# Causal self attention in a decoder kernel: earlier slots for the stack transfers, outputs normalised in column form by GpSimd, and four output transfers instead of sixteen

**Profiler page.** One profiled execution on the slowest core, in us unless ns is written; L12 is line 12 of the kernel. 1 busy time (PEld: TensorE's weight loads), 2 busy tenths in 40 slices (PEclk: granted clock), 3 DMA queues, 4 the chain that ended last, 5 costly groups with the idle time before them and its releaser, 6 DMA issues. The chain is left out here.

```text
span 1417.9 us, 25834 instructions
## 1 busy us (share of the span) xinstructions
PE 1099.8 (78%) x9186; PEld 740.3 (52%) x9273; DVE 839.3 (59%) x2161; ACT 661.8 (47%) x1480; POOL 478.4 (34%) x632
## 2 busy tenths in 40 slices
PE   2389999996589999639999992566777889894774
PEld 2157767774245555316666661444545556662343
DVE  7566666662466565285666663555556665654575
ACT  1146666663134444437778771343343444442221
POOL 0377777781424221051112123333233343321000
PEclk9889999998699999858999995787788999997877
DMA  3400000001322111130000003344334232210001
GB/s 98 76 2 2 1 0 0 0 2 31 44 26 43 27 27 22 31 89 1 0 0 0 0 1 56 38 43 35 34 35 40 43 51 35 38 25 1 0 0 30
DMA packets 65142, 36.38 MB, mean 26 GB/s; under 512 B 31073, under 2 KB 59672, under 8 KB 64920
## 3 DMA queue, kind: packets, MB, share of 16 engines
q1 hardware_dynamic: 56912, 25.03, 10.9%
q0 software_dynamic: 6912, 9.52, 5.4%
q10 hardware_dynamic: 1224, 0.59, 0.1%
HBM read 12.43 MB, written 1.05 MB: 10 GB/s over the span
## 5 line engine op out<-in xcount | busy, mean ns | idle before, releaser
L1101 DVE TENSOR_REDUCE self_peak<-self_scores_max 128x2 f32<-128x512 f32 (+1 forms) x192 | 129.7, 686 | 63.9 <-PE self_scores_max L1215 61.8
L1032 ACT ACTIVATE self_probs<-self_scores_exp 128x1024 f32<-128x1024 f32 (+1 forms) x128 | 103.7, 810 | 105.7 <-PE self_scores_exp L1246 105.5
L1596 DVE TENSOR_TENSOR moe_h_low<-moe_h,moe_h_high 128x512 fp32r<-128x512 f32 x128 | 88.2, 689 | 75.4 <-ACT moe_h_high L1584 74.9
L510 POOL TENSOR_TENSOR seg_swapped<-seg_swapped,table 128x256 f32<-128x256 f32 x128 | 99.8, 780 | 63.9 <-DVE seg_swapped L616 63.9
L558 ACT ACTIVATE seg_probs<-seg_scores,seg_neg_peak 128x80 f32<-128x80 f32 x256 | 80.2, 326 | 81.6 <-DVE seg_neg_peak L619 81.6
L1101 DVE TENSOR_REDUCE cross_peak<-cross_scores_max 128x2 f32<-128x512 f32 x128 | 84.9, 686 | 46.5 <-PE cross_scores_max L1215 45.5
L1581 ACT ACTIVATE moe_h<-moe_h,b 128x512 f32<-128x512 f32 x128 | 84.7, 662 | 38.1 <-PE moe_h L1628 32.8
L1032 ACT ACTIVATE cross_probs<-cross_scores_exp 128x1024 f32<-128x1024 f32 x64 | 65.3, 1023 | 64.6 <-PE cross_scores_exp L1235 62.8
L664 PE MATMUL seg_proj<-seg_xs,seg_w_qkv 128*128 128x256 f32 x256 | 89.1, 434 | 6.6 <-ACT seg_xs L542 5.1
L1573 POOL TENSOR_TENSOR moe_acc<-moe_scaled,moe_acc 128x512 f32<-128x512 f32 x28 | 36.0, 1286 | 144.3 <-DVE moe_scaled L1606 144.3
L1246 PE MATMUL self_scores_exp<-q_stack,k_stack 128*128 128x128 bf16 x768 | 74.4, 226 | 5.7 <-issue 5.6
(11 more groups left out here) (400 smaller groups left out, 2813.7 us busy)
## 6 DMA issues: line engine op xcount, KB each, us to landing
moe_raw<-in_L_ffn_W SPq DMA_DIRECT2D x16, 256.0 KB, 3.1
q_stack<-cross_part SPq DMA_DIRECT2D x48, 64.0 KB
k_stack<-cross_part POOLq DMA_DIRECT2D x48, 64.0 KB, 3.9
self_q_stage<-self_part SPq DMA_DIRECT2D x48, 64.0 KB
self_k_stage<-self_part POOLq DMA_DIRECT2D x48, 64.0 KB, 6.2
q_stack<-self_part SPq DMA_DIRECT2D x48, 64.0 KB
k_stack<-self_part POOLq DMA_DIRECT2D x48, 64.0 KB, 4.2
self_yT<-self_oT SPq DMA_DIRECT2D x128, 8.0 KB
```

The source lines that it names most:

```text
L510: pool.tensor_tensor(swapped[:, r, :], swapped[:, r, :], chip["seg_sin"], ALU.mult).then_inc(sin_ready, 1)
L1032: act.activation(probs[:, n % RING, 0:cols], p2[n % 2][:, 0:cols], ACT.Exp, scale=w["scale"]).then_inc(exp_done, 1)
L1101: dve.reduce_max(peak[:, b, qh, h:h + nh], p1[n % 2][:].rearrange("p (h k) -> p h k", h=nh), AX.X)\
L1596: dve.tensor_tensor(h_part[1][:, s % RING, :], h_ps[s % RING][:], h_part[0][:, s % RING, :], ALU.subtract).then_inc(h_low, 1)
```

**Starting point.**

| what | value |
|---|---|
| median of 3 runs | 1424.98 us |
| profiled execution, its time | 1419.66 us |
| profiled execution, its span | 1417.9 us |
| mean granted clock of TensorE | 0.899 |
| TensorE busy | 1099.8 us, 78% |
| VectorE busy | 839.3 us, 59% |
| ScalarE busy | 661.8 us, 47% |
| GpSimd busy | 478.4 us, 34% |

**Task.**

```python
def _L1_attn_ref(inputs, qkv_kernel, qkv_bias):       # H = 16 heads
    b, s, e = inputs.shape                            # 8, 256, 128
    hidden, heads = (e, H)
    qkv = jnp.einsum('bse,ef->bsf', inputs, qkv_kernel) + qkv_bias
    qkv_heads = qkv.reshape(b, heads, s, -1)
    q, k, v = jnp.split(qkv_heads, 3, axis=-1)
    scale = 1.0 / np.sqrt(2.0 * hidden)
    qk = jnp.einsum('bhse,bhte->bhst', q, k) * scale
    mask = jnp.triu(jnp.full((s, s), -jnp.inf, dtype=jnp.float32), k=1)
    attn = jax.nn.softmax(qk + mask, axis=-1)
    out = jnp.einsum('bhst,bhte->bhse', attn, v).reshape(b, s, e)
    return out
...
    x = x + _L1_attn_ref(_layernorm(x, axis=-1), L1_attn_qkv_kernel, L1_attn_qkv_bias)
    x = x + _L1_xattn_ref(_layernorm(x, axis=-1), ctx_1024, ctx_1024, pos_S2, ...)
    x = x + _L1_ffn_ref(_layernorm(x, axis=-1), ...)
```

**Patch.** The self steps start five slots earlier (layer norm, transposition, projections, parts, stack transfers), the v transposition comes at slot -22 instead of -24, and the copies out of the stage at -23, -22, -20 and -18 instead of -25 to -22. The stage has two buffers instead of one. The heads of an exp/pv unit are taken with a stride of 4, so that 32 partitions of the drained columns hold neighbouring heads. "norm" of a self step no longer transposes: one matmul with a selection matrix spreads each head's sum over its 32 partitions, VectorE takes the reciprocal of the whole 128x512 bank, and GpSimd multiplies four 128x256 pieces per step ("scale"). The transposition "oT" and its ScalarE copy go away, four transfers of 32 KB replace sixteen of 8 KB, and "y" comes at slot 27 instead of 30.

```diff
+        lead = 5 if own_kv else 0
+        put(-43 - lead, 2, "stats")
+        put(-42 - lead, 2, "xn")
+        put(-40 - lead, 4, "xT")
+        put(-34 - lead, 7, "stack")
         if own_kv:
-            for n, slot in enumerate((-37, -36, -33)):
+            for n, slot in enumerate((-43, -42, -39)):
                 put(slot, 4, "proj", n)
...
-            put(-33, 7, "stack_k")
-            put(-32, 7, "v_flat")
-            put(-27, 5, "v_halves")
-            put(-24, 2, "v_rows")
-            for n in range(MOVES):
-                put(-25 + n, 5, "move", n)
-            put(30, 4, "y")
+            put(-39, 7, "stack_k")
+            put(-38, 7, "v_flat")
+            put(-28, 5, "v_halves")
+            put(-22, 8, "v_rows")
+            for n, slot in enumerate((-23, -22, -20, -18)):
+                put(slot, 5, "move", n)
+            put(27, 4, "y")
...
+        if own_kv:
+            put(11, 5, "scale", 0)
+            put(19, 5, "scale", 1)
...
+    def head_of(s, h0, i):
+        return 4 * i + h0 // 4 if is_own(s) else h0 + i
...
-            stage = {k: sb(k + "_stage", [48, HEADS * SEQ], BF16) for k in "qk"}
+            stages = sb("stages", [128, 2, HEADS * SEQ], BF16)
+            stage = {"q": stages[0:48], "k": stages[64:112]}
...
                     elif what == "oT" and own_kv:
-                        sp.wait_ge(misc_free, m(2))
-                        for h in range(HEADS):
-                            sp.dma_start(yT[:, b, 16 * h:16 * h + 16], oT[8 * h:8 * h + 8, b, :]).then_inc(y_in[b], 16)
+                        sp.wait_ge(scaled, after(s, 4, 4))
+                        if s >= TURN:
+                            sp.wait_ge(misc_full, use_of[s - TURN, "y", 0] + 1)
+                        for i in range(4):
+                            sp.dma_start(yT[:, b, 64 * i:64 * i + 64], o_heads[32 * i:32 * i + 8, s % 2, :, :, :]).then_inc(y_in[b], 16)
...
+                    elif what == "scale":
+                        pool.wait_ge(inv_ready, after(s, 2, n + 1))
+                        if n == 0 and s >= 2:
+                            pool.wait_ge(y_in[(s - 2) % TURN], after_turn(s - 2, Y_DMAS, Y_DMAS))
+                        for g in range(2):
+                            of = [t[:, n, 256 * g:256 * g + 256].rearrange("p (q j r) -> p q j r", q=2, j=16) for t in (o_cols, inv_cols)]
+                            pool.tensor_tensor(o_heads[:, r, :, 2 * n + g, :].rearrange("p j (q r) -> p q j r", q=2), *of, ALU.mult)\
+                                .then_inc(scaled, 1)
...
+                    elif what == "norm" and own_kv:          # VectorE
+                        dve.wait_ge(misc_full, m(1))
+                        if s > 0:
+                            dve.wait_ge(scaled, after(s - 1, 4, 2 * n + 2))
+                        dve.reciprocal(inv_cols[:, n, :], misc[:]).then_inc(inv_ready, 1)
+                        dve.wait_ge(inv_ready, after(s, 2, n + 1))
+                        dve.sem_inc(misc_free, 1)
...
+                    elif what == "norm" and own_kv:          # TensorE
+                        pe.wait_ge(pv_free, after(s, 2, n + 2))
+                        mm(misc[:], chip["sum_pick"], o_cols[:, n, :], start=True, stop=True).then_inc(misc_full, 1)
```

More of the change, by code:

```diff
@@ L35 @@
 for _name, _cols in (("ident", 128), ("seg_cos", 256), ("seg_sin", 256), ("cos", 256), ("sin", 256),
-                     ("earlier", EXPERTS * EXPERTS), ("inv_freq", 1), ("rot_sign", 1),
+                     ("earlier", EXPERTS * EXPERTS), ("inv_freq", 1), ("rot_sign", 1), ("sum_pick", 128),
                      ("tri_q", 128), ("tri_k", 128), ("head_tri_q", 128), ("head_tri_k", 128), ("seg_mask", A_KEYS)):
@@ L65, in shape_constants @@
     put("rot_sign", sign)
+    put("sum_pick", p[:, None] == 32 * (p[None, :] // 32) + 8)
     put("tri_q", np.where(p[None, :] > p[:, None], HIDDEN_SCORE, 0))
@@ L754, in schedule @@
             put(-21 + u * 13 // NMAX, 3, "max", u)
-        put(-43, 2, "stats")
-        put(-42, 2, "xn")
+        lead = 5 if own_kv else 0
[3 more added lines that the diff above has]
+        put(-34 - lead, 7, "stack")
         if own_kv:
-            for n, slot in enumerate((-37, -36, -33)):
+            for n, slot in enumerate((-43, -42, -39)):
                 put(slot, 4, "proj", n)
-            for n, (hi, mid) in enumerate(((-36, -35), (-35, -34))):
+            for n, (hi, mid) in enumerate(((-42, -41), (-41, -40))):
                 put(hi, 5, "hi", n)
                 put(mid, 6, "mid", n)
-            put(-33, 7, "stack_k")
-            put(-32, 7, "v_flat")
-            put(-27, 5, "v_halves")
-            put(-24, 2, "v_rows")
-            for n in range(MOVES):
-                put(-25 + n, 5, "move", n)
-            put(30, 4, "y")
+            put(-39, 7, "stack_k")
[5 more added lines that the diff above has]
+            put(27, 4, "y")
         else:
@@ L779, in schedule @@
             put(22, 4, "y")
-        put(-40, 4, "xT")
-        put(-34, 7, "stack")
         put(-8, 4, "parts")
@@ L794, in attention_group @@
     for _, _, step, _, what, n in order:
-        if what in USES:
+        if what in USES and not (what == "oT" and STEP_LAYER[-step] == "self"):
             use_of[-step, what, n] = len(use_of)
@@ L858, in attention_group @@
             yT = sb("yT", [128, TURN, SEQ])
+            inv_cols = sb("inv_cols", [128, 2, 512])
+            o_heads = sb("o_heads", [128, 2, 16, 4, 16])
         if any_ctx:
@@ L888, in attention_group @@
         y_in = [sem(f"y_in{p}") for p in range(TURN)]
-        Y_DMAS = 16 * HEADS
+        scaled = sem("scaled")
+        Y_DMAS = 16 * 4
         def heads_of(stack, p, h, lo, n):
@@ L904, in do @@
                     if what == "stack":
-                        if own_kv and s > 0:
-                            sp.wait_ge(moved, after(s, 2 * MOVES, 0))
+                        if own_kv and s >= 2:
+                            sp.wait_ge(moved, after(s - 1, 2 * MOVES, 0))
                         if not own_kv and s >= TURN:
@@ L916, in do @@
                                 sp.wait_ge(lo_ready, after(s, 2, 1))
-                            q_rows = (stage["q"][8 * i:8 * i + 8, :] if own_kv else q_stack[8 * i:8 * i + 8, b, :, :])
+                            q_rows = (stage["q"][8 * i:8 * i + 8, s % 2, :] if own_kv else q_stack[8 * i:8 * i + 8, b, :, :])
                             sp.dma_start(q_rows, part[:, s % 2, c, 0, :]).then_inc(q_in[b], 16)
@@ L952, in do @@
                     elif what == "stack_k":
-                        if own_kv and s > 0:
-                            pool.wait_ge(moved, after(s, 2 * MOVES, 0))
+                        if own_kv and s >= 2:
+                            pool.wait_ge(moved, after(s - 1, 2 * MOVES, 0))
                         if not own_kv and s >= TURN:
@@ L962, in do @@
                         for i, (c, d) in enumerate(PAIRS):
-                            k_rows = (stage["k"][8 * i:8 * i + 8, :] if own_kv else k_stack[8 * i:8 * i + 8, b, :, :])
+                            k_rows = (stage["k"][8 * i:8 * i + 8, r, :] if own_kv else k_stack[8 * i:8 * i + 8, b, :, :])
                             pool.dma_start(k_rows, part[:, r, d, 1, :]).then_inc(k_in[b], 16)
+                    elif what == "scale":
[6 more added lines that the diff above has]
+                                .then_inc(scaled, 1)
                     elif what == "v_halves":
@@ L1035, in do @@
                         act.wait_ge(probs_free, after(s, NEXP, (n + 1) * HALF + RING))
+                        if s > 0 and is_own(s - 1):
+                            act.wait_ge(scaled, after(s - 1, 4, 2 * n + 2))
                         act.activation(o_cols[:, n, :], pv[:], ACT.Copy).then_inc(pv_free, 1)
-                    elif what == "oT":
+                    elif what == "oT" and not own_kv:
                         act.wait_ge(misc_full, m(1))
[L1039 to L1045, removed]
+                        act.activation(oT[:, b, :], misc[:, 0:SEQ], ACT.Copy).then_inc(misc_free, 1)
                 run(do)
@@ L1110, in do @@
                             dve.tensor_copy(stack[0:48, b, h0:h0 + 8, 128 * half:128 * half + 128].rearrange("p h (j r e) -> p h j r e", j=16, e=2),
-                                            stage[k][:].rearrange("p (j q r h e) -> p q h j r e", j=16, q=2, r=4, h=HEADS)[:, half, h0:h0 + 8])\
+                                            stage[k][:, r, :].rearrange("p (j q r h e) -> p q h j r e", j=16, q=2, r=4, h=HEADS)[:, half, h0:h0 + 8])\
                                .then_inc(moved, 1)
@@ L1156, in do @@
                     w = chip[STEP_LAYER[s]]
-                    if what in USES:
+                    if (s, what, n) in use_of:
                         pe.wait_ge(misc_free, m(1))
@@ L1243, in do @@
                                 for i in range(per_bank):
-                                    h = h0 + i0 + i
```

(5 more changed lines are left out.)

**Estimate beforehand.** The prediction took TensorE in the self steps to be bound by waits for the reordered v. Saving 27.8 - 21.8 = 6.0 us per step over seven to eight steps, about 44 us, gave 1425 - 44 = 1381 us, range 1366 to 1402.

**Effect.** The edit cost 3.4% of the run time.

The changed kernel takes 1474.95 us (median of 4 runs, 1470.83 to 1479.80) against 1423.87 us (4 runs) before. The ratio is 1.0343 with a 95% interval of 1.0319 to 1.0368. The forecast was 1381 us, so both the direction and the size are wrong.

A forecast was written before the change was run, and what follows sets the result against it.

The forecast's parts named there:

- replace small VectorE operations of about equal cost: On VectorE in the self steps: the new reciprocals cost about as much as the small operations they replace.
- VectorE's load in the prediction: VectorE becomes the next limit at 15.8 us per self step, so a step can't fall much under 20 us.
- The wait for v: In the self steps TensorE stands still 51.6 us in seven waits for the reordered v, 7.4 us per step.
- should land near the 21 to 22 us of a cross step: A self step falls from 27.8 to 21.8 us, 6.0 us less over seven to eight steps, about 44 us.
- GpSimd's multiplications: Four added multiplications of perhaps 0.7 us, off the path on an engine busy 9.5 of 30 us.
- fewer output transfers help v: Fewer, larger output transfers shorten the queue that v and k share; no size given.
- the other side: Wait moves to "y" behind GpSimd multiplications and transfers, with costlier reciprocals: 7 us per step stay, about 1430 us; slower 0.04.
- The other half: Full-width reciprocals cost VectorE more than assumed, part of the case at about 1430 us; slower 0.04.

**Why the prediction was wrong.**

**Main cause: the full-width reciprocals.** The change replaced four small reciprocals per self step (128x8, 0.18 us each) by two over 128x512, and each of these takes 3.36 us. With a copy in the place of each reciprocal (0.69 us) and nothing else altered the kernel took 1413.9 us instead of 1475.0: the reciprocals cost 61 us. All the rest of the change together is a gain, about 13 us against the kernel before, which took 1427.1 us when timed beside it (ratio 0.9913).

**The step that failed first** is the sentence that the reciprocals "replace small VectorE operations of about equal cost". Old and new differ by 6.7 against 1.6 us per step (four reciprocals of 0.18 us and four multiplications of 0.22 us before), 5.1 us per step or 41 us in all. "About equal cost" would have wanted 0.8 us for each full-width reciprocal, about what a maximum over 512 columns takes (0.69 us); it measures 3.36 us, 6.6 ns per column against 1.3. VectorE's load in the prediction, 15.8 us per self step, became 169.4 / 8 = 21.2 us. The trace of the kernel before shows the old operations, and a wider reciprocal in a later stage (busy us, mean ns | idle before):

```profile
L1129 DVE RECIPROCAL self_inv_sum<-self_misc 128x8 f32<-128x8 f32 x64 | 8.8, 180 | 60.1 <-PE self_misc L1276 60.1
L1134 DVE TENSOR_TENSOR self_o<-self_misc,self_inv_sum 128x64 f32<-128x64 f32 x64 | 11.4, 220 | 1.1
...
L1789 DVE RECIPROCAL ter_inv<-ter_size 128x16 f32<-128x16 f32 x1 | 0.3, 253 | 0.0
```

From 8 to 16 columns a reciprocal takes 73 ns more, some 9 ns per column. By that slope 512 columns take 4.8 us, an estimate too high but of the right kind. The Trainium skill, in "VectorE: DVE Perf Modes", section "First, the fixed hardware budget", says that a reciprocal runs as a hardware iterative divide with a repeat count of 8. The traces agree in so far as the reciprocal is the slower one, 3355 ns against 689 ns for a copy of the same 128x512 operands, a factor of 4.9; they don't show how it is computed.

**VectorE's extra 43 us became 61 us of kernel time.** Against the kernel with copies, TensorE in the self stretch idled 28 us longer and took 19 us more for the same number of matmuls, at a granted clock of 0.78 against 0.87; the stretch behind it, with the last four reciprocals, added the other 13 us. At each of the 16 reciprocals TensorE stood still for 2.6 to 3.4 us, and at most 1.6 us after its restart its clock was granted at 0.50, 1.2 of 2.4 GHz, while the next matmuls ran. The Trainium skill describes this in "TensorE: Matmul & The Clock Gate", section "What's actually happening": the slow clock is the default, and activity releases it. The traces agree: around the reciprocal at 1064.85 us the clock was 1.00 in the dense work before the standstill and 0.50 after it. In the self stretch TensorE was busy for 91 us at a granted clock under 0.75, against 43 us with the copies. The cost doesn't need the shared PSUM bank to be held: when the bank was copied out in 0.7 us and freed, its waits fell from 34 to 7 us, those for the row maxima rose from 18 to 35 us, and the kernel took 1469.4 us, no clear difference. VectorE's absence from its in-order queue is enough. That kernel gives VectorE 11 us of copies more, so what holding the bank adds by itself stays open.

**The wait for v was read rightly, its worth wasn't.** The forecast was that eight more slots of lead would end TensorE's 51.6 us of waits for the reordered v; they did. From that it took 6.0 us off each self step, 44 us in all, because the step "should land near the 21 to 22 us of a cross step". That took for granted that no other wait comes up and that the clock reaches the 1.00 of the cross steps. With the schedule part of the change alone, and the normalisation, the transfers and "y" as before, the kernel took 1410.2 us, a gain of 17 us against the same 1427.1 us, and a self step took (1094.1 - 885.9) / 8 = 26.0 us. TensorE's time without work in the self stretch fell by 22 us only, since short waits that the long one had hidden came up: 18.8 us for VectorE's row maxima, 14.9 us for the shared bank behind ScalarE. The clock reached 0.84 and not 1.00. Its fall had been partly free before, in the long wait: at a clock under 0.75 TensorE was idle for 37 us and busy for 49 before, idle for 10 and busy for 58 with the lead. So its busy time rose by 8 us for the same work, and of the 22 us 14 were left. Taking away one of the short waits brought little: with the v projection two slots later the 14.9 us were gone, another wait of 8.0 us came up behind the same ScalarE queue, and the kernel took 1408.2 us; with the copies out of the stage ahead of the maxima it took 1405.7 us, not clearly less. What would bring a self step from 26 to the 21 us of a cross step stays open.

**What was right.** The wait for v was the one to remove, and the new slots removed it. GpSimd's multiplications took 0.72 us each, as assumed, and together with the four transfers and the earlier "y" they showed neither gain nor loss (1413.9 us with copies for reciprocals, 1410.2 us with the schedule part alone, intervals that overlap), so no price of theirs is to be seen in the sum; alone they weren't measured. That fewer output transfers help v is borne out by about 1 us: from the issue of v's first transfer to GpSimd's copy it took 11.2 to 11.8 us before and 10.0 to 10.7 us in the changed kernel with the old slots. TensorE never waited for the earlier "y" transfer, which I named as half of the other side. The other half, reciprocals that cost more than assumed, was the outcome; it was priced at 1430 us and given 4%, and the time was 1475 us. The prediction rests on no row for the price of a wide reciprocal, though its whole sum of VectorE's load depends on it.

**The two parts of the change don't add.** With the reciprocals and the old slots the kernel took 1464.5 us, and 1475.0 with the new slots: the new slots are worth 17 us without the reciprocals and cost 10 us with them. In a step of 31 us v came late less often anyway, 17.2 us in all, and with the new slots the waits for the bank behind the reciprocal rose from 17.5 to 34.3 us.

**What to carry to other kernels.**

When a change makes an operation wider, look up the time per column of that very operation, and don't borrow it from another operation of the same shape. Two narrow widths in a trace are enough to tell its kind of size (4.8 us by that slope here, 3.36 us measured). A normalisation that takes reciprocals of sums spread over partitions pays for every copy of the same number: two 128x512 reciprocals here for sums that four of 128x8 had covered. Taking the reciprocals on the narrow sums before they are spread is the obvious repair; no run here tried it. And the time of a long wait isn't the gain of removing it: count what waits next on each engine in order, and whether the faster step really holds the clock up.

**What the runs showed of the hardware.**

A 128x512 reciprocal of VectorE took 3355 ns from PSUM and 3353 ns from SBUF, a copy of the same shape from PSUM 689 ns. In the kernel with the schedule part alone a standstill of TensorE of 2.5 us was followed by work at a granted clock of 0.50 to 0.65 for about 7 us (1046 to 1053 us). A fall of the clock costs by what falls into it: a step with one long wait had 37 us of idle time at the low clock and 49 us of work, one with several short waits 10 us of idle time and 58 us of work (sums over the eight self steps).
